# Four graph-network layers on one core: GpSimd's gather of layer-0 rows waits for the edge scores

### What is the reference?

```python
def _L0_gnn_ref(h, emb_rel, loop_weight, attn_w1, attn_w2, src, dst, etype):
    loop = h @ loop_weight
    hs = h[src]
    hd = h[dst]
    r = emb_rel[etype]
    z = jnp.concatenate([hs, hd, r], axis=1)
    e = jax.nn.leaky_relu(z @ attn_w1 @ attn_w2, negative_slope=0.01)[:, 0]
    m = jax.ops.segment_max(e, dst, num_segments=N)
    ex = jnp.exp(e - m[dst])
    denom = jax.ops.segment_sum(ex, dst, num_segments=N)
    a = ex / denom[dst]
    agg = jax.ops.segment_sum(a[:, None] * hs, dst, num_segments=N)
    ...
    return jax.nn.relu(h_new + loop)

h = jnp.maximum(_layernorm(x, axis=-1), 0.0)
x = x + _L0_gnn_ref(h, ..., src, dst, edge_type_200)
# layers 1 and 2: sums over edges by dst, plain and weighted by edge_weight
# layer 3: attention with 8 heads over the same edges, then a feed-forward
```

### Which lines change?

GpSimd waits, between the gathers of edge records and the gathers of chunks 18 to 97, until all 196 look-up sums are done.

```diff
             for g in range(DG):
                 pool.indirect_dma_start(drow[:, g * 3 * P:(g + 1) * 3 * P], None, d_dense,
                                         bass.IndirectOffsetOnAxis(ap=tk5_i[:, g:g + 1], axis=0)).then_inc(S["drows_in"], 16)
+            pool.wait_ge(S["lk_acc"], LCHUNKS)
             tiles(0, d_h0, 18, NCH)
```

### What does the profiler show before the change?

How to read it: one execution, slowest core, us unless ns; L and a number is a source line. 1 busy time by engine, 2 the same in 40 slices (tenths; PEclk the granted TensorE clock), 3 DMA queues, 4 the chain that set the end, 5 groups by cost and what they waited for, 6 DMA issues and landing times.

```text
span 4229.7 us, 45972 instructions
## 1 busy us (share of the span) xinstructions
PE 2877.1 (68%) x14053; PEld 2263.5 (54%) x14095; DVE 2444.7 (58%) x4262; ACT 628.4 (15%) x759; POOL 2050.7 (48%) x1842
## 2 busy tenths in 40 slices
PE   2976997777773009997989975777400318998994
PEld 2971124677662009997973335666400008997943
DVE  5778997787776108883010018999908454554513
ACT  0000003555452000001430002222100011000011
POOL 2766877777766660000000008777178787776000
PEclk9555555555555555556989988999855555555565
DMA  3324554777777122221548741222021143343000
GB/s 114 99 64 105 142 138 94 170 175 175 169 164 168 17 63 71 80 60 46 186 152 305 260 153 42 52 50 52 23 59 65 47 156 98 99 117 100 1 1 8
DMA packets 247224, 437.87 MB, mean 104 GB/s; under 512 B 140317, under 2 KB 142216, under 8 KB 233527
## 3 DMA queue, kind: packets, MB, share of 16 engines
q10 hardware_dynamic: 126289, 182.23, 15.8%
q1 hardware_dynamic: 61350, 193.14, 12.6%
q0 software_dynamic: 59456, 60.88, 8.5%
HBM read 277.64 MB, written 158.23 MB: 103 GB/s over the span
## 4 chain that ended last, share of the span: by engine, by line
PE 35%; POOL 26%; issue 13%; DVE 12%; DMA 10%; ACT 1%; DVEq 0%; POOLq 0%; SPq 0%; ACTq 0%
POOL ring L624 21%; PE PS L984 8%; PE PS L1186 6%; DMA ring<-d_h,idx_lin 6%; PE PS L1021 4%; PE PS L1157 3%; PE PS L1221 2%; DVE big L1898 2%; DMA d_stash<-ring 2%; PE PS L1288 2%; PE PS L1268 2%; PE PS L1165 2%; PE PS L1211 2%; DVE big L1678 2%; DVE big L1892 1%
## 5 line engine op out<-in xcount | busy, mean ns | idle before, releaser
L624 POOL DMA_INDIRECT ring<-d_h,idx_lin x1568 | 1737.0, 1108 | 1577.7 <-DMA d_h<-Hn 1026.5
L1083 PE MATMUL PS<-qa 128*125 128x150 bf16 x1050 | 416.1, 396 | 157.8 <-DVE big L1601 67.3
L1268 PE MATMUL PS<-arena,s_ring 128*128 x1968 | 432.5, 414 | 31.8 <-issue 20.4
L1268 PEld LDWEIGHTS PS<-arena,s_ring 128*128 128x128 f32 x1968 | 438.6, 331 | 10.0 <-issue 1.4
L1085 PE MATMUL PS<-qa 128*125 128x150 bf16 x1050 | 401.0, 382 | 0.0
L1083 PEld LDWEIGHTS PS<-qa 128*125 128x125 bf16 x1050 | 262.8, 250 | 191.6 <-issue 185.4
L984 PE MATMUL PS<-arena,s_ring 128*125 x1632 | 337.1, 410 | 2.0 <-DVE s_ring L1824 2.0
L984 PEld LDWEIGHTS PS<-arena,s_ring 128*125 128x125 f32 x1632 | 336.4, 326 | 3.0 <-issue 3.0
L1122 PE MATMUL PS<-ident,ends 128*1 128x128 f32 (+3 forms) x8 | 3.0, 374 | 483.1 <-DVEq L1321 483.1
L1824 DVE TENSOR_SCALAR s_ring<-iota_row,arena 128x125 f32<-128x125 f32 x816 | 278.2, 346 | 76.4 <-ACT arena L728 20.1
L1186 PE MATMUL PS<-big,arena 125*64 125x500 f32 (+1 forms) x700 | 267.5, 544 | 25.7 <-DVEq L1321 25.7
(11 more groups left out here) (422 smaller groups left out, 4556.3 us busy)
## 6 DMA issues: line engine op xcount, KB each, us to landing
big<-d_wgt SPq DMA_DIRECT2D x50, 1562.5 KB, 7.6
d_stash<-ring SPq DMA_DIRECT2D x196, 256.0 KB
arena<-d_stash ACTq DMA_DIRECT2D x196, 256.0 KB, 2.8
big<-d_cnt SPq DMA_DIRECT2D x25, 1562.5 KB, 6.6
ring<-d_h,idx_lin POOLq DMA_INDIRECT x1568
d_cnt<-big ACTq DMA_DIRECT2D x13, 1562.5 KB
d_wgt<-big ACTq DMA_DIRECT2D x13, 1562.5 KB
d_cnt<-arena ACTq DMA_DIRECT2D x12, 1562.5 KB
```

What stands on the lines that cost most here:

```text
L624: pool.indirect_dma_start(ring[:, HALF * h + s, :], None, table, bass.IndirectOffsetOnAxis(ap=idx_lin[:, CH * i + s:CH * i + s + 1], axis= ...
L1083: nc.tensor.matmul(bank(3 * half + s // 2, NP, 2 * CW, at), lhs, hot_step(half, s, W, 2 * CW), start=(s % 2 == 0), stop=False, skip_group_ ...
L1268: mm = nc.tensor.matmul(PS[:, bass.ds(place[s] + j % SUMS * BANK, D)], marks[:, j % 2, s, :], arena[:, bass.ds(at[s], D)], start=False, st ...
```

### How fast was the old version?

| what | us |
|---|---|
| time, median of 3 runs (4229.8 to 4249.92) | 4244.81 |
| the profiled execution's own time | 4231.48 |
| its span in the trace | 4229.7 |
| GpSimd's row gathers, both layers (L624), 1568, busy | 1737.0 |
| look-ups' last sum (L1051), 196, first and last start | 348.0 and 662.8 |
| layer-0 sums on TensorE (L984), 1632, busy | 337.1 |
| TensorE busy | 2877.1 |
| VectorE busy | 2444.7 |

### Did it help?

Change in run time: +5.1%.

| | before | after |
|---|---|---|
| time, median of 8 runs, us | 4243.8 (4229.8 to 4249.92) | 4459.2 (4444.81 to 4465.83) |
| span of the profiled execution, us | 4229.7 | 4460.5 |
| last look-up sum (L1051, after L1052) starts, us | 662.8 | 640.6 |
| store of the maxima `d_max0` starts, us | 1359.42 | 1580.69 |
| last layer-0 sum on TensorE (L984, after L985) starts, us | 1922.0 | 2146.0 |

The ratio is 1.0512, with a 95% interval of 1.0493 to 1.0531: the change makes the kernel slower by 215.4 us in the medians. (A ratio here is estimated over all runs of both kernels and need not be the quotient of the two medians. Lines behind L656 are one higher after the change.)

The account below looks back on a forecast made before the run. The prediction took GpSimd's gather to bound the kernel up to the store of the maxima: 4244.8 us plus 266 for 186 gathers moved to the end, less 15 from the look-ups, gives 4496, rounded to 4495 us, range 4440 to 4530.

Parts of the forecast that it names:

- The gather is the path up to the store of the maxima, with little slack: GpSimd's gather bounds the kernel until its last landing at about 1359 us; look-ups and dense blocks end before it.
- What is held comes at the end: Layer 0: the 186 gathers issued from about 361 to 663 us come behind the others, with nothing else left to do.
- The 186 gathers that went beside the look-ups cost 1.43 us each at the end, 266 us: End of the layer-0 gather: 186 moved gathers at the last stretch's 1.43 us add 266 us, or 284 at 1.53.
- the low case: End of the gather: with DMA free of the blocks' stores, little more than 0.97 us per gather, a 230 us tail.
- The look-ups give back about 15 us: Look-ups no longer share DMA with the gather; of VectorE's 25.3 us code-load waits, about 15 us are credited.
- The other gathers keep their pace of 1.53 us beside the dense blocks: Beside the dense blocks: the other 454 of 640 remaining gathers still take 1.53 us each.
- The way to no loss: Layer-0 gather: all 640 at 1.08 us end at 1353 us, time near 4240; chance within 0.5% 0.02, faster 0.01.

### Why was the prediction right, and which term was too large?

The main cause: GpSimd stands still for 272.2 us in the new wait, 176 of the 640 gathers that were left for layer 0 move from beside the look-ups to behind the dense blocks, and at that place nothing else is left to hide them, as the layer-0 softmax waits for the last one: from 1350 to 1577 us TensorE and ScalarE run nothing and VectorE is busy for 0.01 us. 176 gathers at 1.255 us each (the 181 behind 1350 us ended near 1577) are 221 us, and the store of the running maxima starts 221.3 us later. The time rose from 4243.8 to 4459.2 us, by 215.4.

- *The gather is the path up to the store of the maxima, with little slack.* This held, and it had no slack at all: the store, which waits for both, started 21.7 us behind the end of VectorE's scan of the scores, so every delay of the gather moved it. The 21.5 us are what a quicker gather could win: with 161 of the early gathers left out and no wait, the store started that much earlier and was then released by VectorE.
- *What is held comes at the end, and nothing is added but a small change of pace.* This held. With half of the wait (127.9 us) the time was 4349.8 us, half of the loss. With the wait placed behind the 23 chunks that fit beside the look-ups it was 4236.43 us, level with before (ratio 0.9982 to 1.0021). With 161 gathers of those chunks left out GpSimd waited 167.8 us and the time was 4230.82 us, against 4223.46 us for the same work without the wait. So 167.8 us of an idle GpSimd cost 7.4 us where no gather was left to start behind 1350 us.
- *The 186 gathers that went beside the look-ups cost 1.43 us each at the end, 266 us.* This is the term that was too large. They cost 1.255 us each, or 233 us for 186. The pace was read from the last stretch of the kernel before, 1300 to 1350 us, where the DMA engines were 0.93 busy and GpSimd waited for the ring's stores, 6.1 us over 35 gathers or 0.17 us each. In the tail after the change the DMA share is 0.20 and no gather waits for a store: a gather takes 0.94 us of GpSimd (170.46 / 181) and the next starts 0.31 us behind it on average (57.0 / 181), so issue alone sets the pace. The prediction named this pace and its 230 us as the low case; it should have been the likeliest, as the tail runs by definition without the blocks.
- *The look-ups give back about 15 us.* They ended 22.2 us earlier (640.6 against 662.8), of which VectorE's shorter waits for code loads are 25.3 - 8.9 = 16.4; the rest was not traced further. As the new wait ends with the look-ups, 16 gathers thus still went before 665 us, about 20 us at the pace of the end.
- *The other gathers keep their pace of 1.53 us beside the dense blocks.* Nearly: 351 in the stretch from 750 to 1300 us for 360, 1.57 us each, so 9 more came to the end, some 11 us; 3 fewer did by the stretches on either side (665 to 750 us and 1300 to 1350 us). Together, 186 - 16 + 9 - 3 = 176 gathers, 221 us.

The waits of GpSimd's row gathers, before the change from 1300 to 1350 us and after it from 1350 to 1600 us (who waited for whom, us, times, longest):

```profile
POOL ring L624 <- issue: 10.1, 33, 0.3
POOL ring L624 <- DMA d_stash<-ring: 6.1, 2, 3.2
```

```profile
POOL ring L624 <- issue: 57.0, 181, 2.1
```

The forecast of 4495 us was 36 us too high. 30 of them are the tail (266 - 15 = 251 us forecast, 221 us measured), the rest is that the time rose by some 6 us less than the store moved, which is within the spread of the runs. The measured 4459.2 lies inside its range of 4440 to 4530. The way to no loss, all 640 gathers at 1.08 us each, did not come about: even with the DMA free and VectorE idle a gather took 1.25 us from start to start.

### What carries over to other kernels?

An in-order queue that is on the path pays for a hold with the work that it could have done meanwhile: count the instructions that move to where nothing hides them, and price them at the pace of that place, which may be quicker than any stretch in which other work still runs. Then look for what else releases the same step, since it says how much could be won or lost: here VectorE's scan was done 21.7 us before the store that waited for the gather, so a quicker gather could win about that much, and no delay of it was free. Relieving the neighbours helps only as far as what ends last waits for them: look-ups that ended 22 us earlier let the gathers start that much earlier, while VectorE's scan, done 22.7 us earlier, won nothing.

### What did the runs show of the hardware?

The time that GpSimd takes to issue the same gather of 128 rows changes with what VectorE does meanwhile. In the tail after the change, with VectorE idle (timeline: start us, us, engine, line):

```profile
1541.20 0.95 POOL L624 DMA_INDIRECT ring<-d_h,idx_lin  x1 [0.31 <-issue]
1542.45 0.95 POOL L624 DMA_INDIRECT ring<-d_h,idx_lin  x1 [0.30 <-issue]
```

Beside the look-ups, in the kernel before:

```profile
452.98 1.15 POOL L624 DMA_INDIRECT ring<-d_h,idx_lin  x1 [0.30 <-issue]
454.43 2.58 POOL L624 DMA_INDIRECT ring<-d_h,idx_lin  x1 [0.30 <-issue]
457.31 2.31 POOL L624 DMA_INDIRECT ring<-d_h,idx_lin  x1 [0.30 <-issue]
```

```profile
452.17 0.74 DVE L1558 SCALAR_TENSOR_TENSOR s_ring<-qa,mix_id,PS 81x512 bf16<-81x512 uint8 x1
...
453.62 0.74 DVE L1558 SCALAR_TENSOR_TENSOR s_ring<-qa,mix_id,PS 81x512 bf16<-81x512 uint8 x1
...
455.07 0.74 DVE L1558 SCALAR_TENSOR_TENSOR s_ring<-qa,mix_id,PS 81x512 bf16<-81x512 uint8 x1
```

VectorE's round there is 1.45 us long, and these gathers start 1.45 or about two rounds (2.88) apart, in step with VectorE. Half of the 186 gathers from 361 to 665 us start about one round apart; only 18 take over 2 us, as the last two rows do. By stretch, the longer VectorE is busy, the longer a gather takes, while the DMA share follows no such order:

| stretch | VectorE busy | us per gather | DMA share |
|---|---|---|---|
| before, 361 to 665 us | 0.91 | 1.25 | 0.54 |
| before, 750 to 1300 us | 0.79 | 1.11 | 0.75 |
| before, 1300 to 1350 us | 0.44 | 0.97 | 0.93 |
| after, 1350 to 1577 us | 0.00 | 0.94 | 0.20 |

Right behind the look-ups, after the change, a gather beside one wide cast and one two-input operation took 3.28 us:

```profile
660.77 3.29 POOL L624 DMA_INDIRECT ring<-d_h,idx_lin  x1 [0.30 <-issue]
664.36 3.28 POOL L624 DMA_INDIRECT ring<-d_h,idx_lin  x1 [0.30 <-issue]
```

```profile
662.71 1.23 DVE L1576 CAST big<-qa 128x2048 bf16<-128x2048 f32 x1
663.97 2.29 DVE L1578 TENSOR_TENSOR qa<-qa,big 128x2048 f32<-128x2048 f32 x1
666.30 1.23 DVE L1576 CAST big<-qa 128x2048 bf16<-128x2048 f32 x1
```

The two gathers end at 664.06 and 667.64 us, each 0.11 to 0.12 us behind the end of a cast (663.94 and 667.53).

The Trainium skill, page "SBUF — State Buffer", section "SBUF: two separate sides", says that GpSimd can't write a DMA's descriptors while a VectorE operation in a two-port mode holds the port pair that the two share. The stretched gathers agree with that, the last two above all; which of VectorE's operations holds a gather up was not isolated by a run, beside the look-ups least of all. It did not decide the outcome: the gathers that the change took from beside VectorE ran 0.3 us quicker each, and their move still cost 221 us.
